# Moved small products in the head, a third buffer for quantised weights, and a later sum of squares

**Profile.** How to read it: one execution, slowest core, us unless ns; L and a number is a source line. 1 busy time by engine, 2 the same in 40 slices (tenths; PEclk the granted TensorE clock), 3 DMA queues, 4 the chain that set the end, 5 groups by cost and what they waited for, 6 DMA issues and landing times.

```text
span 276.4 us, 5019 instructions; the slowest of 8 cores (274.7 to 276.4 us)
## 1 busy us (share of the span) xinstructions
PE 260.7 (94%) x1859; PEld 206.5 (75%) x1859; DVE 212.7 (77%) x534; ACT 132.3 (48%) x274; POOL 83.2 (30%) x126
## 2 busy tenths in 40 slices
PE   3799799999999997999999999999999999999995
PEld 3789798998787876787877878787878777546444
DVE  2313799999699769786997899699969998633494
ACT  1017445785636265436645473626265456522220
POOL 1006140034060505133850605061543712200140
PEclk9999999999999999999999999999999999999999
DMA  7999999999999999999999999999999990403401
GB/s 139 364 329 334 344 325 347 335 336 301 134 272 318 338 291 359 306 337 327 313 338 281 357 289 372 247 394 244 399 327 307 344 241 31 152 2 92 157 0 42
DMA packets 30376, 74.37 MB, mean 269 GB/s; under 512 B 19715, under 2 KB 20143, under 8 KB 23439
## 3 DMA queue, kind: packets, MB, share of 16 engines
q1 hardware_dynamic: 30055, 73.82, 89.2%
q0 software_dynamic: 144, 0.20, 0.2%
q10 hardware_dynamic: 152, 0.02, 0.0%
HBM read 69.33 MB, written 0.37 MB: 252 GB/s over the span
## 4 chain that ended last, share of the span: by engine, by line
PE 63%; DMA 16%; DVE 10%; ACT 3%; POOL 3%; SPq 2%; issue 1%; POOLq 0%; DVEq 0%; ACTq 0%
PE psG L982 15%; PE psH L982 14%; PE psO L1058 14%; DMA guT<-q_raw 13%; DVE cv L716 5%; PE psY L1030 4%; DMA cwt<-cond_wt 3%; PE psH L1058 3%; PE psS L1009 2%; PE psT L1021 2%; POOL q_raw L451 2%; SPq L307 2%; PE psH L959 1%; ACT cv L504 1%; PE psH L1194 1%
## 5 line engine op out<-in xcount | busy, mean ns | idle before, releaser
L982 PE MATMUL psH<-hT,wq 128*128 128x128 f32 x640 | 74.9, 275 | 2.2 <-DVE cv L716 2.2
L982 PEld LDWEIGHTS psH<-hT,wq 128*128 128x128 f32 x640 | 72.9, 192 | 2.8 <-DVE cv L716 2.8
L716 DVE SCALAR_TENSOR_TENSOR cv<-psH,cw,cv 128x127 f32<-128x127 f32 (+2 forms) x240 | 63.1, 337 | 4.6 <-ACT cv L504 3.7
L982 PE MATMUL psG<-hT,wq 128*128 128x128 f32 x512 | 61.3, 278 | 0.0
L982 PEld LDWEIGHTS psG<-hT,wq 128*128 128x128 f32 x512 | 58.4, 192 | 2.2 <-issue 2.2
L504 ACT ACTIVATE cv<-psH,cb,cw 128x128 f32<-128x128 f32 x80 | 30.1, 456 | 51.3 <-PE psH L982 51.3
L1058 PE MATMUL psO<-wo,xn 128*128 128x512 f32 x112 | 50.6, 593 | 0.0
L451 POOL TENSOR_SCALAR q_raw<-raw 128x1024 bf16<-128x1024 f32 (+1 forms) x15 | 17.5, 1166 | 94.8 <-DMA guT<-q_raw 89.4
L731 DVE TENSOR_TENSOR_SCAN LM<-psS,keep_gt 128x512 f32<-128x512 f32 x32 | 37.2, 1202 | 0.0
L1058 PEld LDWEIGHTS psO<-wo,xn 128*128 128x128 f32 x112 | 20.1, 190 | 19.8 <-issue 16.2
L535 ACT ACTIVATE xn<-xg,ncol 128x128 f32<-128x128 f32 x64 | 20.4, 389 | 29.2 <-DVE xg L755 29.2
(11 more groups left out here) (216 smaller groups left out, 246.1 us busy)
## 6 DMA issues: line engine op xcount, KB each, us to landing
wq<-in_w SPq DMA_DIRECT2D x36, 1024.0 KB, 10.8
wo<-out_w SPq DMA_DIRECT2D x16, 1024.0 KB, 13.5
raw<-w_gate_up SPq DMA_DIRECT2D x11, 512.0 KB, 11.8
raw<-w_down SPq DMA_DIRECT2D x4, 704.0 KB, 9.8
gu_s<-ws_dram SPq DMA_DIRECT2D x1, 1408.0 KB, 7.9
cwt<-cond_wt SPq DMA_DIRECT2D x2, 512.0 KB, 7.5
c2wt<-cond_wt SPq DMA_DIRECT2D x1, 1024.0 KB, 5.7
guT<-q_raw SPq DMA_TRANSPOSE x22, 10.4
```

What stands on the lines that cost most here:

```text
L716: V.scalar_tensor_tensor(cv[c % 2][:, i, back_:SEQ], psH[c % 2][:, i * P:i * P + SEQ - back_], cw[:, QT * c + i, k:k + 1], cv[c % 2][:, i, ...
L982: last = M(ps[:, t * P:(t + 1) * P], wq[i % W_SLOTS][:, k, t * P:(t + 1) * P], hT[:, k, :], start=k == 0, stop=k == KT - 1)
```

**Starting point.**

- median of 3 runs: 278.95 us (278.24 to 280.19)
- profiled execution: 278.12 us; span of its slowest core 276.4 us (cores 274.7 to 276.4)
- TensorE products: 260.7 us busy, 94% of the span
- VectorE: 212.7 us, 77%
- ScalarE: 132.3 us, 48%
- GpSimd: 83.2 us, 30%
- chain that ended last, by engine: PE 63%, DMA 16%, DVE 10%, ACT 3%, POOL 3%
- granted TensorE clock: 9 tenths or more of full speed in every slice
- GpSimd's idle time before the rounding into `q_raw`: 94.8 us, 89.4 of it ended by the transposes `guT<-q_raw`

**Task.**

```python
# x: (8, 128, 512); one sequence a core
def cond(x):                     # dense + routed low-rank adapter
    base   = x @ W.T
    logits = x @ Wr.T + 5 * one_hot(language)
    gates  = softmax over the 2 greatest of 8 logits
    return base + 2 * ((x @ A.T) * gates) @ B
def mamba2(h):                   # 128 heads of 64, 8 groups, state 128
    gate, hBC, dt = split(h @ in_proj_w.T)          # 8192 | 10240 | 128
    hs, B, C = split(silu(causal_conv4(hBC) + conv_b))
    dt  = softplus(dt + dt_bias)
    L   = exp(segment sums of -exp(A_log) * dt)     # lower triangle
    y   = ((C @ B.T) * L) @ (hs * dt) + D * hs
    xg  = y * silu(gate)
    xg  = xg * rsqrt(mean of xg**2 over each of 8 groups + eps) * norm_weight
    return xg @ out_proj_w.T
x = x + mamba2(cond(x))
# then a second adapter, RMS norm, and a feed-forward layer whose weights and
# activations are rounded to 127 steps a row: x + ffn(cond2(x))
```

**Change tried.**

1. Head: the transposition of `hrow` and the label product go ahead of the dense products. The adapter product `cat_` and the transposition of the gates go between the dense groups of the second half.
2. First convolution: `conv_in(0)` goes ahead of the small Silu that brings ScalarE's table; VectorE's wait for the later parameters moves from the first taps to the loop's start.
3. `q_raw` gets three buffers in place of two. Room for the third is made by putting small tensors of the head where `LM` lies.
4. `sum_squares` of the rounds 2 to 12 goes behind the projection of the gate.

```diff
+TURN_SLOTS = 3
...
+        LM, in_LM = region_of(lambda: [sb(f"LM{i}", [P, QH, SEQ], F32) for i in range(2)])
...
-        gexp = sb("gexp", [P, NE, RC], F32)
-        lows = sb("lows", [P, SEQ], F32)
-        Hg = sb("Hg", [P, SEQ], F32)
+        gexp = sb("gexp", [P, NE, RC], F32, in_LM)
+        lows = sb("lows", [P, SEQ], F32, in_LM)
+        Hg = sb("Hg", [P, SEQ], F32, in_LM)
...
-        sp, xa = (sb("t_" + n, [P, SEQ], F32) for n in "sp xa".split())
-        parts = sb("parts", [P, PARTS, SEQ], BF16)
+        sp, xa = (sb("t_" + n, [P, SEQ], F32, in_LM) for n in "sp xa".split())
+        parts = sb("parts", [P, PARTS, SEQ], BF16, in_LM)
...
-        q_raw = [sb(f"q_raw{i}", [P, FP], BF16) for i in range(2)]
+        q_raw = [sb(f"q_raw{i}", [P, FP], BF16) for i in range(TURN_SLOTS)]
...
-            return 16 * sum(turns_of(v) for v in range(u % 2, u, 2))
+            return 16 * sum(turns_of(v) for v in range(u % TURN_SLOTS, u, TURN_SLOTS))
...
-                need(pool, turned[u % 2], turns_before(u))
+                need(pool, turned[u % TURN_SLOTS], turns_before(u))
...
-                    last = A(cv[c % 2][:, i, :], psH[c % 2][:, i * P:(i + 1) * P], ACT.Identity,
-                             bias=cb[:, n:n + 1], scale=cw[:, n, PAD:PAD + 1])
-                last.then_inc(conv_base, 1)
+                    A(cv[c % 2][:, i, :], psH[c % 2][:, i * P:(i + 1) * P], ACT.Identity,
+                      bias=cb[:, n:n + 1], scale=cw[:, n, PAD:PAD + 1]).then_inc(conv_base, 1)
...
+            act.wait_ge(conv_loaded, CONV_LOADS)
+            conv_in(0, bc_index(0) + 1)
+
             act.wait_ge(dt_act, 4)
             A(au[:, 0:1], ex[:, 0:1], ACT.Silu)
-
-            act.wait_ge(conv_loaded, CONV_LOADS)
-            conv_in(0, bc_index(0) + 1)
...
-                dve.wait_ge(conv_base, c + 1)
...
-                        if s:
+                        if not s:
+                            dve.wait_ge(conv_base, QT * (c + 1))
+                        else:
...
-                if c == 0:
-                    dve.wait_ge(par_loaded, PAR_LOADS)
...
+            dve.wait_ge(par_loaded, PAR_LOADS)
             for q in range(NQ):
...
-            for half in range(2):
+            pe.wait_ge(consts, 7)
+            pe.wait_ge(head_loaded, HEAD_LOADS)
+            turn(psT[:, P:P + 2], hrow[:], ident[0:2, 0:2])
+            pe.wait_ge(label_ready, 1)
+            M(psT[:, P + 2:P + 2 + NL], keep_src[0:1, :], lab_row[:], start=True, stop=True).then_inc(label_done, 1)
+            def dense(half, banks):
+
                 pe.wait_ge(cwt_loaded[half], 16)
-                for o in range(KT):
+                for o in banks:
...
+            dense(0, range(KT))
+            dense(1, range(0, 1))
             pe.wait_ge(cat_loaded, 16)
...
             last.then_inc(low_done, 1)
+            dense(1, range(1, 2))
             pe.wait_ge(gexp_done, 1)
             pe.wait_ge(dt_act, 1)
             turn(psT[:, 0:SEQ], gexp[:].rearrange("p e r -> p (e r)"), ident[:]).then_inc(gt_done, 1)
+            dense(1, range(2, KT))
             pe.wait_ge(hg_done, 1)
...
-                if q >= 2 and q % 2 == 0:
+                if q == NQ - 2:
                     sum_squares(q // 2 - 1)
...
                 if q < NQ - 2:
                     project_gate(q + 1)
+                if 2 <= q < NQ - 2 and q % 2 == 0:
+                    sum_squares(q // 2 - 1)
```

More of the change, by code:

```diff
@@ L157, in build @@
         G = sb("G", [P, NG, SEQ], F32)
-        LM = [sb(f"LM{i}", [P, QH, SEQ], F32) for i in range(2)]
         X = [sb(f"X{i}", [P, QH, HP], F32) for i in range(2)]
@@ L244, in build @@
         raw_stats, raw_round, raw_kept = sem("raw_stats"), sem("raw_round"), sem("raw_kept")
-        turned = [sem(f"turned{i}") for i in range(2)]
+        turned = [sem(f"turned{i}") for i in range(TURN_SLOTS)]
         wsT_ready, wsT_kept = sem("wsT_ready"), sem("wsT_kept")
@@ L306, in turn_raw @@
                         n = GU_UNIT * u + i
-                        sy.dma_start_transpose(guT[:, :, n * P:(n + 1) * P], q_raw[u % 2][:, i * DM:(i + 1) * DM]
-                                               ).then_inc(turned[u % 2], 16)
-                else:
-                    sy.dma_start_transpose(wdT[:, :, (u - N_GU) * P:(u - N_GU + 1) * P], q_raw[u % 2][:]
-                                           ).then_inc(turned[u % 2], 16)
+                        sy.dma_start_transpose(guT[:, :, n * P:(n + 1) * P], q_raw[u % TURN_SLOTS][:, i * DM:(i + 1) * DM]
+                                               ).then_inc(turned[u % TURN_SLOTS], 16)
+                else:
+                    sy.dma_start_transpose(wdT[:, :, (u - N_GU) * P:(u - N_GU + 1) * P], q_raw[u % TURN_SLOTS][:]
+                                           ).then_inc(turned[u % TURN_SLOTS], 16)
             sy.dma_start(xT[:], x_t).then_inc(x_loaded, 16)
@@ L447, in keep_raw @@
                 pool.wait_ge(raw_round, u + 1)
-                need(pool, turned[u % 2], turns_before(u))
+                need(pool, turned[u % TURN_SLOTS], turns_before(u))
                 n = GU_UNIT * DM if u < N_GU else FP
-                nc.gpsimd.tensor_scalar(q_raw[u % 2][:, 0:n], raw[u % RAW_SLOTS][:, 0:n], 1.0, -ROUND, ALU.mult, ALU.add).then_inc(raw_kept, 1)
+                nc.gpsimd.tensor_scalar(q_raw[u % TURN_SLOTS][:, 0:n], raw[u % RAW_SLOTS][:, 0:n], 1.0, -ROUND, ALU.mult, ALU.add).then_inc(raw_kept, 1)
             def select_lora():
@@ L1156, in _ @@
             low_rank(1)
-            for i in range(2):
-                pe.wait_ge(turned[i], turns_before(N_UNITS + (N_UNITS + i) % 2))
+            for i in range(TURN_SLOTS):
+                pe.wait_ge(turned[i], 16 * sum(turns_of(v) for v in range(i, N_UNITS, TURN_SLOTS)))
             keep_clock(psH[0], WARM_NORM)
```

**Estimate beforehand.** TensorE was taken to bound the kernel nearly everywhere, busy 94% of the span. Gains of 0.9 us (head and first convolution) and 1.9 us (loop) summed to 2.8, a little lost: 276.4 us, range 275.2 to 278.4.

**Outcome.** Faster: a run takes 1.2% less time than it did.

The median fell from 279.22 us (6 runs; 278.95 without the one of 324.45, and 277.87 at the lowest) to 275.5 us (274.86 to 276.21, 6 runs). The ratio, 275.5 to 278.95, is 0.9876 with a 95% interval of 0.984 to 0.9911: 1.2% faster.

The account below looks back on a forecast made before the run.

Parts of the forecast that it names:

- its largest term: Loop: TensorE's 1.9 us of waits for the sums of squares, in two places, GpSimd being held by the transposes, would go.
- either the third buffer or the new place behind the gate should remove both waits: Loop: one of these two changes would suffice to remove TensorE's two waits for the sums of squares, 1.9 us.
- the buffer gives nothing more: Loop: beyond those waits GpSimd is off the path, so the third buffer brings no further gain.
- The head: Before the first convolution: label products leave the dense stream, the Hg wait is covered; net gain about 0.4 us.
- Covering the 0.58 us wait for `Hg`: Head: the adapter product moves forward and the last dense groups fill TensorE's 0.58 us wait.
- The first convolution: ScalarE's conv ops, formerly behind a 1.28 us table load, begin 0.9 us earlier, the head's 0.4 included; the shift is kept.
- The way to end slower: Loop: group mean some 4 us later on VectorE; odd-round transposes wait 0.6 us in six rounds, costing 3.6 us: 279.8 us.

**Why the prediction came out inside its range.**

**The outcome and its main cause.** The kernel became 1.2% faster, 275.5 us after 278.95 (the median of before without one run of 324.45), where 276.4 was forecast; the larger chance, 0.55, had stood on a change within 1%. The main cause is that two floors went together (a floor is a moment before which the next stage can't go on, however early the work ahead ends): a wait of VectorE for parameters that it did not need yet, and GpSimd's wait for one of its two weight buffers to come free. With the parameter wait alone put back the kernel took 280.4 us, with the third buffer alone taken out 280.3, against 276.0 us of the changed kernel with three buffers on the same chip (there the sums of squares stood at their old place, and the rounds of the loop took 192.64 us on every core, as in the changed kernel). With both floors gone and the head's and ScalarE's order as before, one run on that chip took 277.05 us. On the median core the rounds began 1.95 us earlier (47.03 to 45.08 us) and took 0.4 us less (193.04 to 192.64). The put-back runs show that both had to go, not what each was worth: in the profiled execution of before the parameters held the median core up by 0.1 us, but with either floor in place an earlier start is lost again, and often more is lost, as TensorE's clock falls behind the waits.

On the two profiled slowest cores the sum is nearly right: the rounds began 0.73 us earlier (46.85 to 46.12) where 0.9 was forecast, and took 2.0 us less (194.64 to 192.64) where 1.9 was. That it also gave the time of the kernel is in part luck: its largest term was a wait that seven of the eight cores hardly had, it left out a floor that the change happened to remove and that would have taken the gain back, and it left out the clock.

**The rounds: size right for one core, cause half wrong.** The forecast took 1.9 us from the profiled core's waits for the sums of squares. That core's waits went, but it was the worst of eight: the others had 0.4 us or none. And "either the third buffer or the new place behind the gate should remove both waits" failed. In the changed kernel the third buffer alone is enough: with the sums at their old place, the rounds took 192.64 us on every core. The new place alone is not: with two buffers they took 194.26 to 200.51 us, since GpSimd still waited for the transposes (103 us on one core) and TensorE waited for what follows from its results. That also answers "the buffer gives nothing more": it keeps what the head gains. With the new head but neither loop part, the rounds began 2 us earlier and took 193.09 to 197.95 us, up to 5.3 us more than with three buffers; the ratio to before was 0.9967 (0.992 to 1.0014), no gain.

**The head: mis-sized both ways.** Its net was put at 0.4 us; between the two profiled cores its last products came 0.25 us earlier (18.53 to 18.28). Beginning the dense products behind the label products was priced at a loss of 0.1 to 0.2 us, by the label row that was ready at 8.61 us. The step that failed is that nothing else was asked of the move: it also put the wait for `hrow` ahead, a load of two 0.5 KB rows that lands between 8.3 and 10.2 us. Dense products began at 10.32 us in place of 8.71 (medians). With these products put back between the dense groups, the head's last products began 1.2 us earlier on the median core. Something that the forecast did not see may pay for it: with the label products inside the stream, 12 of 32 cores needed over 9 us from the first dense product to the head's last products, and on these TensorE still ran at its slow pace behind the label products; with them ahead, none of 40 did, 6.1 to 7.6 us each. Why the faster pace comes later there is not shown. Which cores are late differs from execution to execution, so part of the head's 1.36 us on the median (18.59 to 17.23) is that chance: in two other kernels with the old order the median was 16.53 and 17.08; whether the move pays for the slowest of eight in time stays open. Covering the 0.58 us wait for `Hg`, the gated low-rank product, came as foreseen: no core of the changed kernel has it.

**The first convolution: right in size.** Moving ScalarE's conv ops ahead of the table load was priced at 0.5 us beyond the head's 0.4. From the head's last products to the start of the rounds the distance is 28.32 us without the move and 27.84 with it, 0.48 us, on every core that nothing else held. The Trainium skill, "ScalarE: Activation LUTs", section "Table sets: the hidden batching unit", says that cheap functions such as identity appear in every table set; the trace agrees, with no table load between the logarithm at 22.49 us and the conv ops at 23.92. The load that they stood behind now comes after them, at 25.44 us.

**The parameter wait: no term in the sum.** VectorE's wait for the later parameters stood between its first and its second set of convolution taps, which do not read them. The forecast named its move nowhere. On the profiled core the second taps waited 0.9 us for the parameter `ncol`, and the third taps then still waited 1.25 us for ScalarE, so there it was off the path. On five of the eight cores of before it held the rounds up, by 0.1 to 2.4 us: one core with its first taps at 23.27 us began the second at 30.23, another with 26.31 at 31.19. `ncol` was issued near 10 us and landed between 30 and 31.5, while the weights were loading. On the profiled core any gain beyond 0.6 us would have ended at this floor (the rounds' start at 46.85 us, less the second taps at 30.21 and the 16.07 us from there to the rounds on a core held by it): with the wait put back, the rounds began 29.42 to 32.96 us behind the head's last products, against 27.84 without it.

**The clock: no term in the sum.** The forecast priced each wait at its length. With the parameter wait put back, TensorE's granted clock fell to 0.50 to 0.55 behind the wait on five of eight cores, and 32 products took 5.2 to 5.5 us in place of 3.84; with the new head but neither loop part the same happened on three cores behind waits for the sums of squares. The profiled execution of the kernel before shows no such fall, so the forecast could not read it there. But in eight of nine runs of that kernel beside the experiments the slowest core has the mean granted clock of such a stretch (0.994 or less), and in six runs of the changed kernel no core is below 0.998. Which of the two waits set it off in those runs of before is not shown.

**The way to end slower** that the forecast named, the transposes of the odd rounds waiting for a later mean, did appear, but with two buffers only: 1.0 to 2.8 us a core (five waits on the worst). With three the one wait of 0.3 us that most cores had before is left.

What stays open: the two profiled executions differ by 2.67 us (278.12 to 275.45), the medians by 3.45. A fall of the clock in the other runs of before would be large enough for the rest, but their clocks are not on record. Why the kernel before took 281.49 to 285.45 us on one chip of the experiments and 277.28 to 280.75 on the other is open too.

**What to carry to other kernels.**

Read all cores before pricing a wait: the slowest one shows what held it, not what will hold it once that is gone. A wait for data that nothing uses yet, put early "because it has landed by then", becomes a floor as soon as the work ahead gets faster; put it in front of the first use. When a stage is brought forward, ask which slower stream beside it (here rounding and transposing, two buffers deep) will be met next, and change both in one step: here neither half brought the gain alone. And read the granted clock of every core over several runs: a wait of TensorE can cost more than its length, and one profiled execution may not show it.

**What the runs showed of the hardware.**

Two small loads took long for their size: the second 0.5 KB row of `hrow` was issued at 2.5 us and landed at 9.97 (the slowest core after), while the DMA engines moved 175 to 390 GB/s, and the 32 KB of `ncol` took 20 to 22 us, while they moved 306 to 361 GB/s.

TensorE's pace in the head doubled at different times on different cores of one execution. The chain of waits of the slowest core after, four products each (start, us):

```profile
12.78 0.85 PE psG L967 x4
...
17.55 0.45 PE psG L967 x4
```

The granted clock reads 1.00 in both stretches, so here only the durations tell the two levels apart: 0.85 us, near twice 0.45, is taken for the pace of 1.2 GHz, and 0.45 for that of 2.4. Later the granted clock does show it: with the parameter wait put back, it fell to 0.50 on one core after two waits of 1.17 and 2.49 us in the middle of the first convolution. The 32 products behind the second wait took 5.47 us in place of 3.84, 1.63 us on top of the wait's own length. The length of the wait alone does not tell whether it falls: it fell behind one of 1.75 us in the kernel with the new head and neither loop part, and stayed at 1.00 behind one of 2.45 us on another core of the kernel with the wait put back. The Trainium skill, "TensorE: Matmul & The Clock Gate", section "What's actually happening", says that the default state is throttled and that activity releases it; by that rule both are one effect, and the traces agree.
